# First attention: causal scores in tiles of 32 queries and four heads instead of 128 queries and one head

**Profiler page.** One profiled execution on the slowest core, in us unless ns is written; L12 is line 12 of the kernel. 1 busy time (PEld: TensorE's weight loads), 2 busy tenths in 40 slices (PEclk: granted clock), 3 DMA queues, 4 the chain that ended last, 5 costly groups with the idle time before them and its releaser, 6 DMA issues. The chain is left out here.

```text
span 1681.4 us, 36402 instructions
## 1 busy us (share of the span) xinstructions
PE 1574.8 (94%) x11276; PEld 1092.8 (65%) x11276; DVE 1224.7 (73%) x5069; ACT 1054.1 (63%) x3706; POOL 818.3 (49%) x943
## 2 busy tenths in 40 slices
PE   6699999999999999999999999977699997899997
PEld 4466766766767667766767666654477775566664
DVE  6577878877887877877877877753657884666765
ACT  2277777777777777777777777721767775233331
POOL 2546556656656656556556555500747764100101
PEclk9889999999999999999999999968689999999999
DMA  5532222222222222222222222276000000000000
GB/s 171 143 77 68 53 70 65 57 70 64 58 70 65 57 70 61 60 70 59 62 67 59 65 68 58 92 263 211 13 2 2 2 2 1 7 7 7 14 7 13
DMA packets 77872, 102.27 MB, mean 61 GB/s; under 512 B 27081, under 2 KB 35826, under 8 KB 77170
## 3 DMA queue, kind: packets, MB, share of 16 engines
q1 hardware_dynamic: 77298, 99.42, 21.8%
q10 hardware_dynamic: 384, 0.52, 0.1%
HBM read 34.34 MB, written 6.82 MB: 24 GB/s over the span
## 5 line engine op out<-in xcount | busy, mean ns | idle before, releaser
L1110 ACT ACTIVATE at_p<-at_p,at_nm 128x256 f32<-128x256 f32 (+1 forms) x1024 | 455.6, 448 | 216.8 <-DVE at_nm L991 216.7
L839 POOL TENSOR_TENSOR at_p<-at_p,at_rz 128x512 f32<-128x512 f32 x384 | 399.0, 1041 | 344.0 <-DVE at_rz L998 340.1
L1150 PE MATMUL at_psS<-at_kk,at_qT 128*128 128x512 f32 (+1 forms) x1024 | 403.6, 496 | 3.8 <-DVE at_kk L912 3.2
L991 DVE CUSTOM_DVE_ANT_0 at_p<-at_psS,at_e_mask 128x256 f32<-128x256 f32 (+1 forms) x1024 | 311.8, 350 | 86.4 <-PE at_psS L1150 86.2
L1242 PEld LDWEIGHTS at_psT<-main_ident,at_p 128*128 128x128 f32 x1536 | 186.9, 141 | 99.0 <-issue 55.2
L1242 PE MATMUL at_psT<-main_ident,at_p 128*128 128x128 f32 x1536 | 232.8, 274 | 9.2 <-ACT l_pT L731 7.3
L1110 ACT ACTIVATION_READ_ACCUMULATOR at_p<-at_p,at_nm 128x1 f32 x1024 | 194.6, 190 | 0.0
L859 POOL TENSOR_TENSOR main_spare<-at_rc,at_rsn 128x512 f32<-128x512 f32 x128 | 162.9, 1273 | 62.6 <-DVE at_rsn L904 62.5
L1150 PEld LDWEIGHTS at_psS<-at_kk,at_qT 128*128 128x128 f32 x1024 | 164.9, 191 | 28.3 <-issue 14.3
L2362 ACT ACTIVATE moe_s<-moe_ps,moe_e_b 128x512 f32<-128x512 f32 x80 | 55.0, 687 | 164.7 <-PE moe_ps L2522 164.7
L2522 PE MATMUL moe_ps<-main_xT_all,moe_e_w 128*128 128x512 f32 x320 | 152.0, 606 | 0.0
(11 more groups left out here) (338 smaller groups left out, 2939.3 us busy)
## 6 DMA issues: line engine op xcount, KB each, us to landing
at_qT<-main_spare SPq DMA_DIRECT2D x504, 64.0 KB, 2.0
at_kk<-main_spare SPq DMA_DIRECT2D x384, 64.0 KB, 2.0
ffn_w<-w SPq DMA_DIRECT2D x10, 1024.0 KB, 12.4
main_spare<-w SPq DMA_DIRECT2D x6, 1024.0 KB, 6.1
ks_dram<-l_pT SPq DMA_DIRECT2D x12, 256.0 KB, 4.2
at_ksb<-ks_dram SPq DMA_DIRECT2D x16, 192.0 KB, 2.7
main_resid<-x SPq DMA_DIRECT2D x8, 256.0 KB, 5.6
main_at_qk<-w_bias SPq DMA_DIRECT2D x1, 2048.0 KB, 14.8
```

The costliest lines, as they stand in the source:

```text
L839: nc.gpsimd.tensor_tensor(pv, pv, rz[:, r, 0:n_].unsqueeze(2).to_broadcast([128, n_, 512 // n_]), ALU.mult).then_inc(norm_ready, 1)
L991: nc.vector.tensor_tensor_reduce(p[:, s % P_RING, w * i:w * i + w], psS[:, s % 2, w * i:w * i + w], mask[:, 256 - w:256], -1.0, FLT_MAX, A ...
L1110: last = nc.scalar.activation(seg, seg, ACT.Exp, bias=nm[:, r, i:i + 1], scale=-1.0, accum_out=z[:, r, i:i + 1])
L1150: return nc.tensor.matmul(out, lhsT, rhs, start=start, stop=stop, skip_group_check=True)
```

**Old kernel.**

| | us |
|---|---|
| median of 3 runs | 1687.58 (1683.51 to 1689.11) |
| profiled execution, its own time | 1683.55 |
| span in the profile | 1681.4 |
| TensorE busy | 1574.8 (94%) |
| VectorE busy | 1224.7 (73%) |
| ScalarE busy | 1054.1 (63%) |
| GpSimd busy | 818.3 (49%) |
| line 1150, scores (`at_psS`), TensorE busy | 403.6 |
| line 1242, transposes (`at_psT`), TensorE busy | 232.8 |

**Task.**

```python
def _attn(q, k, v, causal):
    scale = 1.0 / math.sqrt(q.shape[-1])
    s = jnp.einsum('bhqd,bhkd->bhqk', q, k) * scale
    if causal:
        Tq, Tk = (s.shape[-2], s.shape[-1])
        mask = jnp.tril(jnp.ones((Tq, Tk), dtype=bool))
        s = jnp.where(mask, s, jnp.finfo(s.dtype).min)
    return jnp.einsum('bhqk,bhkd->bhqd', jax.nn.softmax(s, axis=-1), v)
...
a1 = _attn(q, k1, v1, causal=True)
a2 = _attn(q, ks, vs, causal=False)
a3 = _attn(q, kw, vw, causal=True)
out = g[:, 0] * a1 + g[:, 1] * a2 + g[:, 2] * a3
```

**Modification.** Every unit now holds 32 queries of each of the four heads of a group, one head on each 32-column group of TensorE. Tile i (queries 32i to 32i+31) is scored against 32(i+1) keys only. The units of a group are the tiles 7; 4; 2 and 3; 5; 6; 0 and 1. Maximum, exponential and scaling are cut to the same widths; the places of the probabilities become six, one for each unit of a group, and what lies beyond a tile's keys is set to zero once. The transposes stay as they are, but land in another layout, which the value products read in pieces of 32. The mask becomes one of 32 x 32. The copies of the input, `xT` and `xTv`, go; TensorE reads `xT_all`.

```diff
-HEADS = [(0,), (1,), (0, 1), (2,), (3,), (2, 3)]
+TILES = [(7,), (4,), (2, 3), (5,), (6,), (0, 1)]
...
-LAG, P_RING = 3, 4
+LAG, P_RING = 3, GROUP_UNITS
...
+def keys_of(i):
+
+    return 32 * (i + 1)
+
+
+def segments_of(u):
+
+    if KIND[u % 6] == "hi":
+        (i,) = TILES[u % 6]
+        w = keys_of(i)
+        return [(slice(w * a, w * a + w), slice(256 * a, 256 * a + w), w) for a in range(2)]
+    return [(slice(256 * n + keys_of(i) * a, 256 * n + keys_of(i) * a + keys_of(i)), slice(256 * n + 128 * a, 256 * n + 128 * a + keys_of(i)), keys_of(i))
+            for n, i in enumerate(TILES[u % 6]) for a in range(2)]
...
+                            for u in range(GROUP_UNITS):
+                                for n, i in enumerate(TILES[u]):
+                                    block = 256 if KIND[u] == "hi" else 128
+                                    beyond = p[:, u, 2 * block * n:2 * block * n + 2 * block].rearrange("p (a x) -> p a x", a=2)[:, :, keys_of(i):block]
+                                    if keys_of(i) < block:
+                                        last = nc.gpsimd.memset(beyond, 0.0)
+                            last.then_inc(p_zero, 1)
...
-                            pv = p[:, r, :].rearrange("p (a k) -> p a k", a=n_)
+                            w = max(w for _, _, w in segments_of(u))
+                            pv = p[:, r, :].rearrange("p (a k) -> p a k", a=n_)[:, :, 0:w]
...
-                        nc.vector.tensor_copy(xT[:], g["xT_all"][:, ds(T * t.pb, T)]).then_inc(xT_loaded, 1)
...
-                            for i in range(n_):
-                                nc.vector.tensor_tensor_reduce(p[:, s % P_RING, w * i:w * i + w], psS[:, s % 2, w * i:w * i + w],
+                            for i, (of_bank, of_p, w) in enumerate(segments_of(s)):
+                                nc.vector.tensor_tensor_reduce(p[:, s % P_RING, of_p], psS[:, s % 2, of_bank],
...
-                        (j,) = HEADS[u % 6]
-                        head = 1 + 4 * j + k
-                        last = mm(bank, qT[:, j, k, 128:256], kk[:, 0:head + 1:head, :])
+                        (i,) = TILES[u % 6]
+                        for j in range(4):
+                            head = 1 + 4 * j + k
+                            last = mm(bank[32 * j:32 * j + 32, 0:2 * keys_of(i)], qT[:, j, k, 32 * i:32 * i + 32], kk[:, 0:head + 1:head, 0:keys_of(i)])
                     else:
-                        for i, j in enumerate(HEADS[u % 6]):
-                            head = 1 + 4 * j + k
-                            last = mm(bank[:, 256 * i:256 * i + 256], qT[:, j, k, 0:128], kk[:, 0:head + 1:head, 0:128], i == 0, i == 1)
+                        for n, i in enumerate(TILES[u % 6]):
+                            for j in range(4):
+                                head = 1 + 4 * j + k
+                                last = mm(bank[32 * j:32 * j + 32, 256 * n:256 * n + 2 * keys_of(i)], qT[:, j, k, 32 * i:32 * i + 32],
+                                          kk[:, 0:head + 1:head, 0:keys_of(i)], n == 0, n == 1)
...
-                        last = nc.tensor.transpose(psT[:, u % 2, 128 * i:128 * i + 128], p[:, r, 128 * i:128 * i + 128], ident[:])
+                        block = 128 * (2 * (i % 2) + i // 2 if KIND[u % 6] == "hi" else i)
+                        last = nc.tensor.transpose(psT[:, u % 2, 128 * i:128 * i + 128], p[:, r, block:block + 128], ident[:])
...
-                                cols = slice(0, 256) if tile == 0 else slice(256, 384)
+                                probs = (pT_first if tile == 0 else pT_after)[:, k % 2, :, a, j, :]
                                 last = mm(out[32 * j:32 * j + 32, 128 * tile:256], val[:, a, tile, 128 * k + 32 * j:128 * k + 32 * j + 32],
-                                          pT[:, k % 2, j, a, cols], False, a == 1 and tile == 1)
+                                          probs, False, a == 1 and tile == 1)
```

More of the change, by code:

```diff
@@ L43, in causal_constants @@
     mask = np.tile(np.where(above, NEG, 0.0).astype(np.float32), (1, 4))
-    mask_after = np.concatenate([np.zeros((128, 128), np.float32), mask[:, 0:128]], 1)
+    mask_after = np.concatenate([np.zeros((128, 224), np.float32), np.tile(mask[0:32, 0:32], (4, 1))], 1)
     mask1 = np.concatenate([np.tile(ident[0:32, 0:32], (4, 4)), np.tile(mask[0:32, 0:32], (4, 1))], 1)
@@ L627, in phase_attend0 @@
         rope_t = g["at0"].at["rope_t"]
-        xT = ph.sb("xT", [C, T])
-        xTv = ph.sb("xTv", [C, T])
         sq = ph.sb("sq", [128, 2, QL])
@@ L666, in phase_attend0 @@
         rz = ph.sb("rz", [128, P_RING, 4])
-        pT = g["pT"][:].rearrange("p (k j a x) -> p k j a x", k=2, j=4, a=2)
+        pT = g["pT"][:].rearrange("p (k x) -> p k x", k=2)
+        pT_first = pT[:, :, 0:2048].rearrange("p k (i a j q) -> p k i a j q", i=8, a=2, j=4)
+        pT_after = pT[:, :, 2048:3072].rearrange("p k (i a j q) -> p k i a j q", i=4, a=2, j=4)
         oT = ph.sb("oT", [128, 4, T])
@@ L681, in S @@
             return sem("at0_" + n)
-        xTv_loaded = S("xTv_loaded")
+        p_zero = S("p_zero")
         loaded = g["at0"].loaded
-        const, xT_loaded, sel_loaded, vsd_loaded = S("const"), S("xT_loaded"), S("sel_loaded"), S("vsd_loaded")
+        const, sel_loaded, vsd_loaded = S("const"), S("sel_loaded"), S("vsd_loaded")
         scores_full, max_ready, exp_ready, recip_ready, norm_ready, pT_full = (S(n) for n in (
@@ L725, in evacuate @@
         def evacuate(copy, u):
-            k, (j0, *more) = u // 6, HEADS[u % 6]
+            k, i = u // 6, TILES[u % 6][0]
             bank = psT[:, u % 2, :]
             if KIND[u % 6] == "hi":
-                return copy(pT[:, k % 2, j0, :, 128:384], bank.rearrange("p (a x) -> p a x", a=2))
-            return copy(pT[:, k % 2, j0:j0 + 2, :, 0:128], bank.rearrange("p (j a x) -> p j a x", j=2, a=2))
+                at = 256 * i
+                return copy(pT[:, k % 2, 1024:3072].rearrange("p (b x) -> p b x", b=2)[:, :, at - 1024:at - 1024 + 256],
+                            bank.rearrange("p (b x) -> p b x", b=2))
+            return copy(pT[:, k % 2, 256 * i:256 * i + 512], bank)
         def emptied(n, t):
@@ L832, in body @@
                             pool.wait_ge(kk_zero, 1)
+                            for u in range(GROUP_UNITS):
[5 more added lines that the diff above has]
+                            last.then_inc(p_zero, 1)
+                            pool.wait_ge(p_zero, 1)
                         if t.stage(s, 1):
@@ L837, in body @@
                             n_ = 2 if KIND[u % 6] == "hi" else 4
-                            pv = p[:, r, :].rearrange("p (a k) -> p a k", a=n_)
-                            nc.gpsimd.tensor_tensor(pv, pv, rz[:, r, 0:n_].unsqueeze(2).to_broadcast([128, n_, 512 // n_]),
+                            w = max(w for _, _, w in segments_of(u))
+                            pv = p[:, r, :].rearrange("p (a k) -> p a k", a=n_)[:, :, 0:w]
+                            nc.gpsimd.tensor_tensor(pv, pv, rz[:, r, 0:n_].unsqueeze(2).to_broadcast([128, n_, w]),
                                                     ALU.mult).then_inc(norm_ready, 1)
@@ L976, in body @@
                         dve.wait_ge(selected_stored, SELECTED_DMAS)
[L977 to L981, removed]
-                        nc.vector.tensor_copy(xT[:], g["xT_all"][:, ds(T * t.pb, T)]).then_inc(xT_loaded, 1)
+                        dve.wait_ge(p_zero, 1)
                     for s in range(SLOTS):
@@ L986, in body @@
                         if t.attends and s < UNITS:
-                            n_ = 2 if KIND[s % 6] == "hi" else 4
-                            w = 512 // n_
                             dve.wait_ge(scores_full, t.unit(s))
-                            for i in range(n_):
-                                nc.vector.tensor_tensor_reduce(p[:, s % P_RING, w * i:w * i + w], psS[:, s % 2, w * i:w * i + w],
+                            for i, (of_bank, of_p, w) in enumerate(segments_of(s)):
+                                nc.vector.tensor_tensor_reduce(p[:, s % P_RING, of_p], psS[:, s % 2, of_bank],
                                                                mask[:, 256 - w:256], -1.0, FLT_MAX, ALU.add, ALU.min, nm[:, s % P_RING, i:i + 1]).then_inc(max_ready, 1)
@@ L1104, in body @@
                             r = s % P_RING
-                            n_ = 2 if KIND[s % 6] == "hi" else 4
-                            w = 512 // n_
-                            for i in range(n_):
+                            for i, (_, of_p, w) in enumerate(segments_of(s)):
                                 act.wait_ge(max_ready, t.segments(s, i + 1))
-                                seg = p[:, r, w * i:w * i + w]
+                                seg = p[:, r, of_p]
                                 last = nc.scalar.activation(seg, seg, ACT.Exp,
@@ L1117, in body @@
                             task("latents", t)
[L1118 to L1122, removed]
```

(10 more changed lines are left out.)

**Forecast.** TensorE was taken as the bound: scores falling from 5.2 to 4.2-4.6 us a group save 40 to 65 us over 64 groups; with some new waits, 51 us off gives 1636 us, range 1610 to 1662.

**Effect.** Change in run time: -1.0%.

The changed kernel takes 1666.1 us (median of 4 runs, 1661.31 to 1669.81); the ratio to the kernel before is 0.9896, 95% interval 0.9873 to 0.9918. It is faster, by about 1% (the medians, 1687.58 and 1666.1, lie 21.5 us apart, 1.3%), a third to two fifths of the forecast 51 us, and outside the range. A fourth execution of the kernel before took 2647.58 us; it counts as slow and stands in none of these figures.

What follows compares the result with a forecast made beforehand.

Steps and rivals of the forecast that it cites:

- the forecast 51 us: Whole kernel: 51 us off, giving 1636 us, range 1610 to 1662.
- TensorE is the bound, VectorE sheds work: Stage where the change acts: TensorE, busy 296.3 of 300 us, sets the pace; VectorE sheds about 0.8 us a group.
- Four heads side by side, 2304 columns in place of 3072: Scores on TensorE: four heads run side by side at 0.84 ns a column, 3.87 us a group against 5.2.
- rounds and narrow tiles: Scores: 16 rounds at 0.019 us add 0.3 us a group; tiles of 64, 128 and 192 columns add about 0.4.
- The sum of the saving: Scores on TensorE: 4.2 to 4.6 us a group, saving 0.6 to 1.0, or 40 to 65 us over 64 groups.
- The direction: Whole kernel: faster, chance 0.91; within 0.3%, 0.04; slower, 0.05.
- Uneven slots and new waits: TensorE behind the softmax chain: uneven slots should cost some new waits, so 51 us was taken from 40 to 65.
- Narrow tiles limited to 45 ns a record: Score tiles of 64, 128 and 192 columns: eight records need 0.36 us at the values' 45 ns, adding about 0.4 us.
- The rival, 64 loads of 109 ns in series and 1800 us: Scores' weight loads stop hiding: 7.0 us a group against 5.2, plus 113 us, about 1800 us; chance of slower 0.05.

**Why the prediction had the direction right and the size wrong.**

**The main cause.** The change broke TensorE's work into many short stretches of 32-column matmuls, and each passage between 128-column and 32-column weights costs time. A turn (one sequence) has 24 such stretches in place of 6, since most score blocks now stand between transposes and projections with 128-column weights. In the traces a weight load runs ahead of its matmul, behind the one before, where both have 128 columns; at all 613 passages looked at in the changed kernel (150 to 950 us) it starts only with its own first matmul.

With as many score columns on 128-column weights (scores of other queries), and so without the new passages, the kernel took 1619.0 us in its one run and a turn 59.02 us, against 63.46 before and 62.55 changed. So the fewer columns are worth 4.4 us a turn, and 3.5 were lost again. Leaving out idle time of TensorE the loss is larger, 4.25 us (58.22 to 62.47), 0.24 for each of the 18 new stretches. That run also has a quarter of the score matmuls; two others keep every matmul and change the order alone. With the stretches cut from 24 to 14 the kernel took 1645.3 us in place of 1666.1; with six stretches more, 1715.2.

The Trainium skill states in "TensorEngine Tiling (Array Packing)", Key Properties, that "Changing tiling mode (not just tile) drains the TensorE". The traces fit this: the scores' weights were loaded 0.11 us ahead of their matmul in the kernel before and start together with it in the changed one, and the four transposes ahead of them take 0.54 us in place of 0.43. How much of the price is the draining and how much the load is not shown.

**TensorE is the bound, VectorE sheds work: right.** TensorE was busy for 296.3 of 300 us before and for 299.6 after, at the full granted clock; no other engine took over. VectorE's busy time fell from 50.8 to 47.6 us a turn, the forecast 0.8 us a group.

**Four heads side by side, 2304 columns in place of 3072: right; the gain on the scores right partly by luck.** The 448-column block of four heads took 0.89 us, not four times that, and the scores' own share of a turn fell from 21.41 to 18.50 us, 0.73 us a group, inside the forecast 0.6 to 1.0. But the extra 0.3 to 0.7 us a group that the forecast put on rounds and narrow tiles is not what the blocks lost. They lost the passages: five of the six blocks of a group take 0.135 us more than the same columns on 128-column weights, the block of 64 and 128 columns 0.02, 0.70 us in all.

**The sum of the saving: the step that failed.** It took the gain on the score records, 40 to 65 us, for the gain of the engine (51 us, 3.2 us a turn), and priced the new form at 0.019 us a round plus slow narrow tiles. Left out was what the passages do to records that the change did not touch: the transposes rose by 1.89 us a turn and the projections and their like by 1.44. Against the 2.91 us gained on the scores and 1.31 on the rest this left 0.9 us a turn. The sign was in the trace before: the score unit right behind the value products started at 504.74 us and its successor at 505.70, 0.96 us, where a unit with 128-column neighbours took 0.86, and its weight load started only with it. From the kernel before, TensorE and then its weight loads:

```profile
505.70 1.89 PE L1150 MATMUL at_psM<-at_nqT,l_w_q 96*128 96x256 f32 x8
```

```profile
504.74 0.30 PEld L1150 LDWEIGHTS at_psS<-at_kk,at_qT 128*128 128x128 f32 x2 [0.20 <-issue]
```

The prediction read only the 0.86 us as the unit's time. The 0.15 us that the value products took beyond their columns it spread over their 8 rounds; it is about what one whole stretch loses (0.135 us in a score block).

**The direction: right, but barely by the forecast's own reason.** Leaving out idle time, TensorE's turn fell only from 62.68 to 62.47 us, 0.2 us, some 3 us in 16 turns. The other 0.7 of the 0.91 us that the turn lost (63.46 to 62.55) is idle time that went.

**Uneven slots and new waits: wrong.** The changed kernel waits less than before (0.4 us idle in 300 against 3.7). With the scores on 128-column weights TensorE still idled for 4.1 us of 300, so it seems that the time of the passages fell in part into these waits; that is argued, not shown. New waits came with another order of the scores: about 1.0 us a turn with the scores in pairs.

**Narrow tiles limited to 45 ns a record: wrong.** With the two tiles of a unit parted by transposes, the eight records of 64 columns took 0.25 us, 31 ns each; the 45 ns had been read off records of 128 and 256 columns, which their columns filled.

**The rival, 64 loads of 109 ns in series and 1800 us: wrong.** Eight loads of one block were done in 0.16 us; within a stretch they overlap. Loads did stop hiding, but only at its ends.

**What to carry to other kernels.**

When matmuls are cut to a quarter of the array's columns, count the passages between widths, not only the columns: here one stretch cost 0.24 to 0.36 us, at 0.25 the time of some 300 columns at 0.84 ns. Short stretches put side by side gave 21 us of 1666 here. Price a new form of work by the start-to-start times of its neighbours too, ahead and behind, in a place of the old trace where that form already occurs. TensorE at 99.9% busy (299.63 of 300 us) held exposed loads inside its records.

**What was not expected of the hardware.**

A 32-column stretch lengthens the work on both sides of it: the four transposes ahead by about 0.1 us (0.54 for 0.43), the four projection records behind by 0.1 (0.96 for 0.86), and the block itself by 0.13 (1.00 us for 512 columns where the form with 128-column weights takes 0.86). The three add up to 0.33 us, more than the mean of 0.24; the block of 64 and 128 columns, for one, loses only 0.02 (0.47 us for 0.45). Two units in one stretch pay this once: with the scores in pairs, 384 and 448 columns took 1.54 us together (504.71 to 506.25) where the two alone take 0.78 and 0.89.

Scores issued ahead of their slot are no gain by themselves: in the kernel before, pairs cost 0.4 us a turn. The narrowest tiles did not reach the rate on 128-column weights either: the block of 64 and 128 columns took 0.45 us there, where 384 columns at 0.84 ns would be 0.32. That is most of why 4.4 us a turn came of the fewer columns and not the 5.2 that the rate gives (768 columns x 2 passes x 4 groups x 0.84 ns).
